# First stage of a two-layer graph network: one of four adjacency tiles multiplied as plain float32, masks a group late, set-up loads reordered, loops unrolled

### Which function is being tuned?

```python
def l0(h, adj, gat_W, gat_a, ...):                # adj serves as node and edge adjacency
    off = adj.at[idx, idx].add(-diag(adj))
    node_support = off @ h                        # first stage: "sums"
    edge_output = gru(node_support, h, ...)
    for i in range(3):                            # three heads
        hW = h @ gat_W[i]
        hp, hm = (off > 0) @ hW, (off < 0) @ hW   # first stage: masks
        e_plus, e_minus = leaky_relu([hp, hm] @ a), leaky_relu([hm, hp] @ a)  # "scores"
        att = softmax(where(off > 0, e_plus, where(off < 0, e_minus, NEG_INF)))
        edge_support += (att * off) @ hW
    return diag * edge_output + diag * gru(edge_support / 3, h, ...)
x = layernorm(x + l0(x, adj, ...))
x = layernorm(x + relu(normalized(adj + I) @ (x @ W.T)))
```

### What does the change do?

In each group of four tiles, three are split as before and the fourth is multiplied as it was loaded: one plain float32 product of `x_rows` and `adj_t`, in place of three float32r products. `high` and `low` shrink to three tiles. Sums and masks get counters of their own; TensorE issues the masks of group n-1 after the sums of group n. `adj_t` has six slots, `negative` three. In the set-up, the small loads go to ScalarE's queue, `x_cols` and `x_rows` come in halves with the first adjacency group between them, and the small products with `wa` and their split are done in two halves around the first group. All loops of the first stage are unrolled in Python instead of hardware loops, and semaphores of a side path of the second stage share those of its main path. The diff, cut to its core (left out, beside what is replaced: semaphore declarations, the move from dynamic to constant slices, and the renaming in the second stage):

```diff
         RING = 4
+        ADJ = 6
+        SPLIT = GROUP - 1
+        NEGATIVES = 3
+        PIECES = (slice(0, TILES // 2), slice(TILES // 2, TILES))
+        LAST_TURN = GROUPS * CHUNKS
...
-        adj_t = sbuf("p0_adj_t", [P, RING, GROUP, CHUNK])
-        high = sbuf("p0_high", [P, RING, GROUP, CHUNK], F32R)
-        low = sbuf("p0_low", [P, 2, GROUP, CHUNK], F32R)
+        adj_t = sbuf("p0_adj_t", [P, ADJ, GROUP, CHUNK])
+        high = sbuf("p0_high", [P, RING, SPLIT, CHUNK], F32R)
+        low = sbuf("p0_low", [P, 2, SPLIT, CHUNK], F32R)
         signs = sbuf("p0_signs", [P, RING, GROUP, CHUNK], BF16)
-        negative = sbuf("p0_negative", [P, 2, GROUP, CHUNK], BF16)
+        negative = sbuf("p0_negative", [P, NEGATIVES, GROUP, CHUNK], BF16)
...
+            def load_adj(n):
+                c, g = divmod(n, GROUPS)
+                if n >= ADJ:
+                    sync.wait_ge(group_summed, n - ADJ + 1)
+                    sync.wait_ge(signs_ready, n - ADJ + 1)
+                sync.dma_start(adj_t[:, n % ADJ], io["adj_c"][c, g]).then_inc(in_adj[n % ADJ], 16)
+            for i in range(2):
+                sync.dma_start(x_cols[:, i * N // 2:(i + 1) * N // 2], io["x_cols"][:, i * N // 2:(i + 1) * N // 2]) \
+                    .then_inc(in_x[i], 16)
+            load_adj(0)
+            for i in range(2):
+                sync.dma_start(x_rows[:, PIECES[i]],
+                               io["x"].rearrange("(t p) h -> p t h", p=P)[:, PIECES[i]]).then_inc(in_x_rows[i], 16)
+            for n in range(1, LAST_TURN):
+                load_adj(n)
             sync.wait_ge(flag_ready, 1)
...
+            def round_adj(n):
+                act.wait_ge(in_adj[n % ADJ], 16 * (n // ADJ + 1))
+                if n >= RING:
+                    act.wait_ge(group_summed, n - RING + 1)
+                nc.scalar.copy(high[:, n % RING], adj_t[:, n % ADJ, 0:SPLIT]).then_inc(high_ready, 1)
+            def find_signs(n):
+                if n >= RING:
+                    act.wait_ge(group_masked, n - RING + 1)
+                nc.scalar.activation(signs[:, n % RING], adj_t[:, n % ADJ], ACT.Sign).then_inc(signs_ready, 1)
+            def round_x(q):
+                part = slice(q * TILES // QUARTERS, (q + 1) * TILES // QUARTERS)
+                act.wait_ge(in_x_rows[q // 2], 16)
+                nc.scalar.copy(x_high[:, part], x_rows[:, part]).then_inc(x_high_ready, 1)
+            act.dma_start(w[:], io["w_t"]).then_inc(in_w, 16)
+            act.dma_start(a[:], io["a"]).then_inc(in_w, 16)
+            act.dma_start(select[:], io["select"]).then_inc(in_w, 16)
+            act.dma_start(select_diag[:], io["select_diag"]).then_inc(in_w, 16)
+            act.dma_start(limit[:], io["limit"]).then_inc(in_w, 16)
             load_diag(0, 0)
...
+            round_adj(0)
+            round_x(0)
+            round_x(1)
+            find_signs(0)
+            round_adj(1)
+            round_x(2)
+            round_x(3)
+            find_signs(1)
+            for n in range(2, LAST_TURN):
+                c, g = divmod(n, GROUPS)
+                round_adj(n)
+                find_signs(n)
+                if c and g == 5:
+                    raw_scores(c - 1, (c - 1) % 2)
+                if c and g == 7:
+                    store(c - 1, (c - 1) % 2, c == CHUNKS - 1)
             raw_scores(CHUNKS - 1, 1)
...
+            def rest_of_x(q):
                 part = slice(q * TILES // QUARTERS, (q + 1) * TILES // QUARTERS)
...
+            def split_u(i):
+                piece = PIECES[i]
+                before = (2 * SPLITS - 1) * i
+                dve.wait_ge(u_summed, i + 1)
+                nc.vector.tensor_copy(u[:, piece], ps_setup[:, piece.start * SCORES:piece.stop * SCORES]
+                                      .rearrange("p (t s) -> p t s", s=SCORES)).then_inc(u_step, 1)
+                dve.wait_ge(u_step, before + 1)
+                source = u[:, piece]
+                for s in range(SPLITS):
+                    part = u_parts[:, piece, 1 + s * SCORES:1 + (s + 1) * SCORES]
+                    last = nc.vector.tensor_copy(part, source)
+                    last.then_inc(u_ready if s == SPLITS - 1 else u_step, 1)
+                    if s < SPLITS - 1:
+                        dve.wait_ge(u_step, before + 2 * s + 2)
+                        nc.vector.tensor_tensor(rest[:, s, piece], source, part, ALU.subtract).then_inc(u_step, 1)
+                        dve.wait_ge(u_step, before + 2 * s + 3)
+                        source = rest[:, s, piece]
             def diag_scores(c, half, i):
...
+                dve.wait_ge(group_masked, GROUPS * (c + 1))
                 nc.vector.tensor_copy(terms[:, half], ps_masks[half][:]).then_inc(terms_ready, 1)
...
                 dve.wait_ge(diag_x_ready, c + 1)
+                dve.wait_ge(group_summed, GROUPS * (c + 1))
                 wait(dve, out_sums[half], 16 * i)
...
+            def rest_of_adj(n):
+                dve.wait_ge(high_ready, n + 1)
+                if n >= 2:
+                    dve.wait_ge(group_summed, n - 1)
+                nc.vector.tensor_tensor(low[:, n % 2], adj_t[:, n % ADJ, 0:SPLIT], high[:, n % RING].bitcast(F32),
+                                        ALU.subtract).then_inc(low_ready, 1)
+            def find_negative(n):
+                dve.wait_ge(signs_ready, n + 1)
+                if n >= NEGATIVES:
+                    dve.wait_ge(group_masked, n - NEGATIVES + 1)
+                nc.vector.tensor_scalar(negative[:, n % NEGATIVES], signs[:, n % RING], 0.0, None, ALU.is_lt) \
+                  .then_inc(negative_ready, 1)
+            split_u(0)
+            rest_of_adj(0)
+            rest_of_x(0)
+            rest_of_x(1)
+            find_negative(0)
+            rest_of_adj(1)
+            split_u(1)
+            rest_of_x(2)
+            rest_of_x(3)
+            find_negative(1)
+            for n in range(2, LAST_TURN):
+                c, g = divmod(n, GROUPS)
+                rest_of_adj(n)
+                find_negative(n)
+                if c:
+                    d, half, i = c - 1, (c - 1) % 2, (c - 1) // 2
+                    if g == 1:
+                        diag_scores(d, half, i)
+                    if g == 2:
+                        mask_sums(d, half)
+                    if g == 3:
+                        neighbour_sums(d, half, i)
+                    if g == 6:
+                        final_scores(d, half, i)
             c, i = CHUNKS - 1, CHUNKS // 2 - 1
...
+            def sum_u(i):
+                for t in range(PIECES[i].start, PIECES[i].stop):
+                    last = nc.tensor.matmul(ps_setup[:, t * SCORES:(t + 1) * SCORES],
+                                            x_cols[:, t * P:(t + 1) * P], wa[:], start=True, stop=True)
+                last.then_inc(u_summed, 1)
             def score_sum(c, half):
...
+            def sum_diag(c):
                 wait(pe, terms_ready, c - 1)
...
+                nc.tensor.matmul(ps_diag[c % 2][0:2 * BAND, :], wa_placed[:], x_cols[:, c * CHUNK:(c + 1) * CHUNK],
                                  start=True, stop=True).then_inc(diag_summed, 1)
...
+            def sum_group(n):
+                c, g = divmod(n, GROUPS)
+                bank = ps_sums[c % 2][:]
+                if g == 0:
+                    wait(pe, sums_ready, c - 1)
+                if c == 0:
+                    pe.wait_ge(x_low_ready, g // 2 + 1)
+                pe.wait_ge(low_ready, n + 1)
+                t = g * GROUP + SPLIT
+                nc.tensor.matmul(bank, x_rows[:, t, :], adj_t[:, n % ADJ, SPLIT], start=g == 0, stop=False)
+                for k in range(SPLIT):
+                    t = g * GROUP + k
+                    adj_high, adj_low = high[:, n % RING, k], low[:, n % 2, k]
+                    nc.tensor.matmul(bank, x_high[:, t, :], adj_high, start=False, stop=False)
+                    nc.tensor.matmul(bank, x_low[:, t, :], adj_high, start=False, stop=False)
+                    last = nc.tensor.matmul(bank, x_high[:, t, :], adj_low, start=False,
+                                            stop=g == GROUPS - 1 and k == SPLIT - 1)
+                last.then_inc(group_summed, 1)
+            def sum_masks(n):
+                c, g = divmod(n, GROUPS)
+                if g == 0:
+                    wait(pe, terms_ready, c - 1)
+                pe.wait_ge(negative_ready, n + 1)
+                for k in range(GROUP):
+                    t = g * GROUP + k
+                    first, final = t < 2, t >= TILES - 2
+                    for kind, mask in ((NEG, negative[:, n % NEGATIVES, k, :]), (SIGNED, signs[:, n % RING, k, :])):
+                        at = kind + t % 2 * ODD
+                        last = nc.tensor.matmul(ps_masks[c % 2][at:at + BAND, :], u_parts[:, t, :], mask,
+                                                start=first, stop=final)
+                last.then_inc(group_masked, 1)
+            pe.wait_ge(wa_ready, 3)
```

(93 more changed lines are left out.)

18 lines of the change are left out of this document (removed).

### Where does the old version spend its time?

How to read it: one execution, slowest core, us unless ns; L and a number is a source line. 1 busy time by engine, 2 the same in 40 slices (tenths; PEclk the granted TensorE clock), 3 DMA queues, 4 the chain that set the end, 5 groups by cost and what they waited for, 6 DMA issues and landing times. The chain is left out here.

```text
span 1585.9 us, 19060 instructions
## 1 busy us (share of the span) xinstructions
PE 1369.5 (86%) x6272; PEld 941.7 (59%) x6272; DVE 1341.6 (85%) x1235; ACT 1106.9 (70%) x1058; POOL 599.1 (38%) x468
## 2 busy tenths in 40 slices
PE   6999999359989999899899899898988388489997
PEld 5655555226656666566566566665655266368786
DVE  4888888549999999998999999999998178987886
ACT  5988999177777777777777777777655165666674
POOL 0000000015557557557566566566665033120000
PEclk9999999769999999999999999999999599699999
DMA  7877777454545545455455455453221534389894
GB/s 284 278 274 263 279 271 258 119 230 145 160 146 159 165 148 159 154 160 157 155 158 161 154 159 166 151 162 120 80 87 54 160 98 148 109 298 353 324 379 179
DMA packets 71891, 295.93 MB, mean 187 GB/s; under 512 B 8812, under 2 KB 14444, under 8 KB 53916
## 3 DMA queue, kind: packets, MB, share of 16 engines
q1 hardware_dynamic: 68108, 288.41, 54.1%
q10 hardware_dynamic: 3696, 6.46, 1.1%
HBM read 288.38 MB, written 6.46 MB: 186 GB/s over the span
## 5 line engine op out<-in xcount | busy, mean ns | idle before, releaser
L702 POOL TENSOR_TENSOR p_weighted_low<-p_weighted,p_weighted_high 128x512 fp32r<-128x512 f32 x384 | 497.1, 1310 | 350.0 <-ACT p_weighted_high L807 350.0
L807 ACT CAST p_weighted_high<-p_weighted 128x1536 fp32r<-128x1536 f32 x256 | 378.5, 1479 | 223.3 <-DVE p_weighted L979 216.4
L979 DVE TENSOR_TENSOR p_weighted<-p_ps_look,p_adj_t 128x1536 f32<-128x1536 f32 x256 | 449.5, 1756 | 60.9 <-DVE p_weighted_low L988 38.3
L988 DVE TENSOR_TENSOR p_weighted_low<-p_weighted,p_weighted_high 128x1024 fp32r<-128x1024 f32 (+1 forms) x256 | 355.5, 1389 | 0.4 <-ACT p_weighted_high L807 0.4
L1151 PE MATMUL p_ps_gathered<-p_weighted_high,x_high 128*128 128x512 f32 x768 | 246.1, 422 | 0.1
L1151 PE MATMUL p_ps_gathered<-p_weighted_low,x_high 128*128 128x512 f32 x768 | 228.1, 398 | 2.5 <-POOL p_weighted_low L702 2.0
L1151 PE MATMUL p_ps_gathered<-p_weighted_high,x_low 128*128 128x512 f32 x768 | 229.2, 400 | 0.0
L1140 PE MATMUL p_ps_look<-p_chosen,p_table 32*128 32x512 f32 x768 | 129.3, 497 | 75.6 <-DVE p_weighted L979 74.7
L322 DVE TENSOR_TENSOR p_low<-p_adj_t,p_high 128x2048 fp32r<-128x2048 f32 x64 | 146.3, 2286 | 34.5 <-PE p_ps_masks L405 31.9
L1151 PEld LDWEIGHTS p_ps_gathered<-p_weighted_high,x_high 128*128 128x128 f32 x768 | 135.3, 190 | 62.7 <-issue 35.2
L1151 PEld LDWEIGHTS p_ps_gathered<-p_weighted_low,x_high 128*128 128x128 f32 x768 | 145.7, 190 | 40.4 <-POOL p_weighted_low L702 2.9
(11 more groups left out here) (147 smaller groups left out, 1825.8 us busy)
## 6 DMA issues: line engine op xcount, KB each, us to landing
p_adj_t<-in_adj_c SPq DMA_DIRECT2D x138, 1024.0 KB, 5.3
p_stage<-in_adj SPq DMA_DIRECT2D x128, 512.0 KB, 3.9
p_adj_t<-in_adj_c SPq DMA_DIRECT2D x108, 512.0 KB, 3.6
p_diag<-in_diag_row ACTq DMA_DIRECT2D x8, 256.0 KB, 4.0
p_x_cols<-in_x_cols SPq DMA_DIRECT2D x1, 2048.0 KB, 8.0
neighbour_sums<-p_sums ACTq DMA_DIRECT2D x8, 256.0 KB, 4.0
edge_support<-p_support_t ACTq DMA_DIRECT2D x8, 256.0 KB, 2.2
p_inputs<-neighbour_sums SPq DMA_DIRECT2D x8, 256.0 KB, 2.9
```

Of the source, the lines that this page charges most:

```text
L702: nc.gpsimd.tensor_tensor(weighted_low[:, m % LEAD, h], weighted[:, m % LEAD, h], weighted_high[:, m % LEAD, h].bitcast(F32), ALU.subtract) \
L807: nc.scalar.copy(weighted_high[:, m % LEAD], weighted[:, m % LEAD]).then_inc(high_ready, 1)
L979: nc.vector.tensor_tensor(weighted[:, m % LEAD], ps_look[:], adj_t[:, i % ADJ, k].unsqueeze(1).broadcast_to([P, HEADS, CHUNK]), ALU.mult). ...
L988: nc.vector.tensor_tensor(weighted_low[:, m % LEAD, heads], weighted[:, m % LEAD, heads], weighted_high[:, m % LEAD, heads].bitcast(F32), ...
```

### What were the times without the change?

| | |
|---|---|
| Time, median of 3 (lowest to highest) | 1587.07 us (1581.97 to 1587.08) |
| Profiled execution: time, span | 1587.7 us, 1585.9 us |
| Busy in the span: PE, DVE, ACT, POOL | 1369.5, 1341.6, 1106.9, 599.1 us |
| Window 40 to 280 us (first stage), each 40 us: PE busy | 36.69 to 40.00 us |
| the same: DVE busy, ACT busy | 33.26 to 35.66 us, 32.04 to 38.54 us |
| the same: granted TensorE clock, DMA | 1.00, 242 to 283 GB/s |
| Window 0 to 40 us: PE, DVE, ACT busy; DMA | 27.01, 17.31, 22.92 us; 281 GB/s |

### Faster or slower?

About level: a run takes 0.32% more time than it did.

The changed kernel takes 1589.87 us (median of 20 executions, 1585.21 to 1595.94), the kernel before, measured beside it, 1584.81 us (median of 20; one of them took 7192.85 us). The ratio is 1.0032, 95% interval 1.0019 to 1.0044: about 5.1 us slower, clear of the noise.

What follows compares the result with a forecast made beforehand. TensorE was taken as nearly full in the first stage; 2 to 3 us from vanished waits and about 3 us from an earlier start, later stages unchanged, made about 5 us less: 1582 us, 8 in 10 between 1573 and 1592.

Steps and rivals of the forecast that it cites:

- TensorE's work grows by about 0.17 us a group: First stage: one float32 product (0.89 us) replaces three sums of 0.24 us, 3.54 to 3.71 us a group, 11 us over 64.
- The waits of TensorE for VectorE go: First stage: the first product's wait, 1.65 us a chunk, vanishes; chunk 32.95 to 32.6 us, 2 to 3 us less over eight.
- The sums start some 10 us sooner: Start of first stage: first sum at 30.22 us could come some 10 us sooner; about 3 us stay after set-up costs.
- Later stages don't change: Stages behind the first: no change in time, so they add nothing to the expected gain of about 5 us.
- The strongest way to the other side: First stage: float32 product costs say 1.15 us, chunk 34.7 us, kernel about 1598 us; slower by over 0.5% given 0.12.

### Why was the prediction wrong?

It forecast 1582 us, 5 us less than before, in a range of 1573 to 1592; the kernel became 5.1 us slower (1589.87 us, ratio 1.0032).

- *TensorE's work grows by about 0.17 us a group, since a plain float32 product costs about 0.89 us and three float32r products go.* Right: a group takes 3.70 us, forecast 3.71, and the product 0.85 us.
- *The waits of TensorE for VectorE go, so a chunk takes 32.6 us instead of 32.95, 2 to 3 us less over eight chunks.* Right for a chunk: 32.53 us, and no wait is left. But only six chunks gained, 2.5 us together; the first had no wait to lose and took 0.9 us more, and the last took as long as before. The credit also went to the wrong part. With every tile split again, and late masks, separate counters and unrolled loops kept, a chunk took 31.80 us. The float32 tile costs 0.73 us a chunk, 5.8 us over eight, to relieve an engine that had enough room once the masks came a group late.
- *The sums start some 10 us sooner, of which the second half of the small products and slow first loads eat most, and 3 us stay.* This step failed first. The sums start 4.15 us sooner, and the third group 2.15 us later. The two things named were the right ones, but no price stood beside either. The five small loads, moved to a second queue beside the large ones, ended TensorE's first wait at 12.60 instead of 5.63 us (with them alone put back at the head the first stage ended 5.7 us sooner). The second half of the small products, put between the first two groups, took 4.3 us, and the next group ran at the lower clock (with all of them in one piece ahead of the groups the first stage ended 3.2 us sooner).
- *Later stages don't change.* This step failed too. Cut after the first stage, the changed kernel took 311.40 us against 310.42 us of the kernel before, 1.0 us more; the other 4 us of the 5.1 arose in stages whose work is the same, at a lower clock (0.9485 against 0.958 in the mean over the whole kernel). That their time isn't fixed by their work was shown on the kernel before: three idle copies at the end of its first stage, 1.0 us together, made it slower by a ratio of 1.0064 (1.0040 to 1.0088), at a mean clock of 0.9515 instead of 0.9595.

The main cause of the measured outcome is the new set-up. With the old set-up put back, and the float32 tile, the late masks, the six slots and the unrolled loops kept, the kernel took 1580.06 us, a ratio of 0.9978 (0.9959 to 0.9996) where the full change has 1.0032. Of the difference of 0.54%, about 8.6 us, 4.2 us lie in the first stage (311.40 against 307.22 us in the cut kernels), and about 4 us in the later stages with their lower clock. Splitting the fourth tile again, with the new set-up kept, also took the loss away (1585.83 us, ratio 1.0004); but the price of the float32 product was in the forecast's sum and came out right, and that of the set-up was not. The strongest way to the other side that the prediction named, a dearer float32 product, was not it.

What stays open is why the later stages run at a lower clock with the new set-up, and so whether the 4 us would follow any other change of the first stage. Counting the chunk boundaries of the attention stage at which the clock falls doesn't answer it: it fell at three before and at five after, yet in these two executions the stages behind the first took 1286.9 and 1287.6 us. Sixteen idle small products between the first two groups, put into the kernel with the old set-up, left the median of the mean clock at 0.958, so the fall of the clock at the start is probably not what carries over; but two of the five executions took 1591.65 and 1592.06 us, at 0.953 and 0.950, and the ratio of 1.0038 (1.0011 to 1.0066) leaves room for a loss behind the first stage. Nor was a kernel tried that has both the old set-up and every tile split, though each alone was a gain on the changed kernel.

### What carries over to other kernels?

Before a load is moved to a second queue, look at what waits for it first: here about 220 KB beside megabytes landed 6.7 us later than ahead of them. When an engine has slack only after another reordering, make the reordering alone first; moving its work to the engine that is full may cost more than it gives. A saving that is counted per chunk should be checked against the first and the last chunk, which may not have the wait that goes. A difference of a few microseconds at the front of a long kernel should be timed on the front alone too, since the later stages can answer to a shift of one microsecond with several.

### What did the runs show of the hardware?

- Small loads on one queue share the DMA engines with large ones on another. With about 220 KB of them issued on ScalarE's queue from 0.75 us on, beside two loads of 1 MB each and more on the other, TensorE's wait for the last ended at 12.60 us; issued ahead on the same queue, at 5.90 us. The two 1 MB loads, issued at 0.75 and 1.2 us, landed within 5.6 to 7.7 us of their issue, before the small ones. The Trainium skill ("DMA: Bandwidth & Descriptors", Queues, rings and completion order) says that each DMA engine takes turns between the queues it has work for; no run here shows the turns, only that a second queue did not let the small loads pass.
- TensorE can be busy without a gap and yet leave at the lower clock: before 32 records of 128x6 products back to back (31.16 to 35.43 us) the float32r products stood 0.24 us apart, behind them 0.43 us, and the granted clock went from 1.00 to 0.50 at about 34 us, while they ran. With the same products added to the kernel with the old set-up (33.94 to 37.43 us) it fell too, at about 38.4 us, just behind them.
- The unchanged attention and update stages are not a constant: with 1.0 us of idle copies ahead of them the whole kernel went from 1582.18 to 1591.60 us.
